# One transformer block on one core: packed matmuls in the attention, routing counts carried through TensorE, finer scatter steps, another order of work

## The chip, the core and the metric
The kernel runs on 1 core of one Trainium2 chip. The metric is the device time of one execution in microseconds (us). A core has five engines that run side by side, each with its own queue in program order: TensorE (PE, matmuls), VectorE (DVE), ScalarE (ACT), GpSimd (POOL) and SyncE (SP), which here only issues DMAs. They meet through semaphores alone.

## What is computed
An input of 2 sequences (batches) with 2048 tokens of 128 numbers passes through a gated attention block and a mixture of experts. All is float32.

```
h = layernorm(x)*(1+ca)+sa;  u = layernorm(h)*w+b
qk = silu(u@Wqk.T);  v = silu(u@Wv.T) (256 wide);  gate = silu(u@Wg.T)
quad_q, lin_q, quad_k, lin_k = rope(qk*gamma[i] + beta[i])          # 32 wide each
att = relu(quad_q@quad_k.T/64 + bias)**2                             # inside groups of 64 tokens
quad_out = att@v;  lin_kv = lin_k.T@v / n (over the whole sequence);  lin_out = lin_q@lin_kv
x = x + ga * layernorm((gate*(quad_out+lin_out))@Wo.T)
h2 = layernorm(x)*(1+cb)+sb;  logits = h2@router.T;  two experts of 8 per token
each (token, choice) gets a place in its expert's buffer (at most 1280 of them per choice)
y = gelu(h_expert@w1[e])@w2[e];  x = x + gb * sum over both choices of gate_k*y
```

## The kernel before, in words
The 4096 tokens are 8 units of 512 (units 0 to 3 are batch 0, 4 to 7 batch 1), and a unit is 4 tiles of 128 tokens. For each unit the steps are: two layer norms (`stats_x`, `root_x`, `norm_x`, `modulate_x`, `stats_u`, `root_u`, `norm_u`), a transposition (`turn_z`, `z_columns`), projections (`project_qk`, `project_a`, `project_b`), the four heads (`silu_qk`, `rotate`, `quad_k`, `turn_lin_k`, `lin_k`), the running sum of lin_kv (`lin_kv` on TensorE, `sum_lkv` on VectorE), the attention (`scores`, `square`, `attend`, `gated`), the output (`project_out`, `bias_y`, `root_y`, `norm_y`, `weigh_y`, `add_y`) and the router (`stats_x2`, `root_x2`, `norm_x2`, `turn_h`, `h_columns`, `logits`, `choose`, `places`, `rows`). `choose` finds the two experts of a token and writes a one-hot tile `oh`; `places` counts with matmuls how many tokens chose each expert up to this one; `rows` turns the counts into row numbers of the buffer `to_experts`. `attend` of a batch needs lin_kv summed over the batch's four units.

`scatter_a` and `scatter_b` then write a unit's rows to `to_experts` in memory, with one indirect DMA per tile and choice, issued by GpSimd (8 per unit, 64 in all). When a batch is routed, `totals` and `table` (VectorE) compute where each expert's rows lie, `pads` (SP) fills gaps, and the batch's 39 blocks of 128 rows are worked off, 78 in all. A block is: `load` (SP brings in the rows; for the first block of a batch SP waits here for all 32 scatters of that batch), `load_w1` (SP, four in flight), `turn_x` (transposition, TensorE), `x_columns` (ScalarE), `first` (4 matmuls), `gelu`, `second` (4 matmuls), `scale` (VectorE) and `put` (GpSimd, one indirect DMA to `from_experts`). Eight row buffers rotate, so `meta` of a block waits for the `put` eight blocks earlier to have landed. At the end `load_y`, `sum_y` and `store` fetch, add and write out.

All engines take their steps from one written-out list, `SCHEDULE` (lines 77 to 171): each engine walks the list and executes those steps that are its own, in the order of the list. So the list fixes the order of each queue, and a step whose input is late holds up all later steps of its engine.

Lines that the change and the prediction touch: memsets on GpSimd L451 to L456 and the copy of the token marks L458; `inverse_root` L466 and L469; `scatter` L479; `put` L516; `x_columns` L612; `square_relu` L710 and L718; `gated` L728; `choose` L746 to L759; `rows_of` L766 to L776; `lin_kv` L979; `scores` L987; `attend` L999 and L1001; `project_out` L1009; `logits` L1024; `places` L1034 to L1038; `turn_x` L1046; `first` L1053; `second` L1069; `load` L432.

## Time and profile before
| | us |
|---|---|
| median of 3 runs | 391.05 (386.54 to 392.16) |
| the profiled execution, its own time | 384.23 |
| its span, first to last instruction | 382.4 |

| engine | busy us | share |
|---|---|---|
| PE matmul | 305.2 | 80% |
| PE weight load | 264.5 | 69% |
| POOL | 226.2 | 59% |
| DVE | 205.4 | 54% |
| ACT | 193.7 | 51% |

Busy time counts the time in which at least one instruction of the engine is under way. The mean granted TensorE clock of the execution is 0.915 of full speed. Shares are means over very unlike stages: until about 170 us the attention, from there to 367 us the 78 blocks with the rest of batch 1's attention and routing in between, then the sums.

### The profile page before, as it was taken

The page shows a single profiled execution, that of the slowest core. Times are in us where ns is not written, and L with a number is a line of the kernel's source. Part 1 is how long each engine was busy: PE and PEld are TensorE (multiplying, and loading weights), DVE is VectorE, ACT ScalarE, POOL GpSimd, SP SyncE. Part 2 cuts the span into 40 slices and gives each one's busy share as a digit, 9 for nine tenths or more (in the row PEclk, how much of TensorE's full clock was granted, in tenths as well). Part 3 has the DMA queues.
Part 4 walks back from the last instruction along what each step waited for, and adds up shares of the span by engine and source line. Part 5 has one row for each costly group of instructions (what it writes and reads, how often), then busy time and mean ns, then how long its engine had stood idle before and what let it go on. Part 6 is the DMA issues. An engine that isn't in the chain of part 4 may idle for free.

```text
span 382.4 us, 8133 instructions
## 1 busy us (share of the span) xinstructions
PE 305.2 (80%) x2180; PEld 264.5 (69%) x2180; DVE 205.4 (54%) x875; ACT 193.7 (51%) x387; POOL 226.2 (59%) x252
## 2 busy tenths in 40 slices
PE   3048986999996979289599759999989798989930
PEld 2024553878874549279598659999989798989920
DVE  1977569598899666988836481222222122312115
ACT  2376896868669620134428432545554354545400
POOL 5787328862384277742787777776554676745430
PEclk9758999999999869879869996999999999999975
DMA  8998000000010011352355465886658977576317
GB/s 254 403 364 244 1 2 2 2 0 2 8 51 0 8 50 56 95 136 49 100 144 168 127 178 148 222 228 205 192 154 259 340 209 240 170 223 194 96 51 283
DMA packets 43178, 54.08 MB, mean 141 GB/s; under 512 B 6366, under 2 KB 27494, under 8 KB 42880
## 3 DMA queue, kind: packets, MB, share of 16 engines
q1 hardware_dynamic: 38592, 45.09, 39.3%
q0 software_dynamic: 4544, 8.47, 6.4%
q8 instruction: 21, 0.34, 0.4%
q14 instruction: 21, 0.17, 0.1%
HBM read 37.59 MB, written 16.86 MB: 142 GB/s over the span
## 4 chain that ended last, share of the span: by engine, by line
PE 51%; POOL 13%; issue 12%; DVE 11%; ACT 6%; DMA 5%; SPq 0%; POOLq 0%; ACTq 0%; DVEq 0%
PE bank L1069 16%; PE bank L1053 15%; POOL to_experts L479 7%; PE bank L966 3%; PE bank L955 3%; POOL rstd L466 3%; PE bank L960 2%; PE bank L1009 2%; PE bank L979 2%; PE bank L999 2%; PE bank L1001 2%; PE bank L1046 2%; DMA from_experts<-z,dest 2%; POOL from_experts L516 2%; DMA to_experts<-hx,target 2%
## 5 line engine op out<-in xcount | busy, mean ns | idle before, releaser
L516 POOL DMA_INDIRECT from_experts<-z,dest x78 | 75.9, 973 | 54.6 <-DVE z L837 42.5
L1069 PE MATMUL bank<-w_s,qb 128*128 x624 | 88.2, 287 | 15.8 <-ACT qb L618 5.4
L1069 PEld LDWEIGHTS bank<-w_s,qb 128*128 128x128 f32 x624 | 79.6, 200 | 18.7 <-issue 18.6
L837 DVE SCALAR_TENSOR_TENSOR z<-bank,weight,mod 128x128 f32<-128x128 f32 x78 | 27.4, 351 | 115.1 <-PE bank L1069 115.0
L479 POOL DMA_INDIRECT to_experts<-hx,target x64 | 63.8, 998 | 28.7 <-issue 18.0
L618 ACT ACTIVATE qb<-bank 128x512 f32<-128x512 f32 x78 | 46.5, 596 | 58.0 <-PE bank L1053 57.9
L466 POOL TENSOR_TENSOR rstd<-var,half 128x4 f32<-128x4 f32 x32 | 34.0, 1061 | 37.1 <-DVE var L680 36.9
L612 ACT ACTIVATE zT<-bank,turn_mod 128x128 f32<-128x128 f32 x78 | 35.6, 456 | 35.4 <-PE bank L1046 35.4
L1053 PE MATMUL bank<-zT,xn 128*128 128x128 f32 x304 | 43.4, 289 | 1.3 <-ACT zT L612 1.3
L1053 PE MATMUL bank<-zT,qa 128*128 128x128 f32 x320 | 42.4, 276 | 0.0
L1053 PEld LDWEIGHTS bank<-zT,xn 128*128 128x128 f32 x304 | 39.9, 205 | 1.7 <-ACT zT L612 1.5
L1053 PEld LDWEIGHTS bank<-zT,qa 128*128 128x128 f32 x320 | 38.9, 192 | 0.2 <-issue 0.2
L999 PE MATMUL bank<-headsT,lkv 128*128 128x128 f32 x128 | 25.4, 281 | 0.0
L1001 PE MATMUL bank<-att,v 128*128 128x128 f32 x128 | 25.0, 278 | 0.0
L1046 PE MATMUL bank<-con,xb 128*128 128x128 f32 x78 | 21.5, 276 | 3.8 <-ACT zT L612 1.9
L1009 PE MATMUL bank<-wo_s,go 128*128 128x128 f32 x128 | 17.8, 298 | 7.2 <-DVE go L728 7.2
L531 ACT ACTIVATE yn<-y,nmr,rstd 128x128 f32<-128x128 f32 x32 | 13.2, 483 | 19.0 <-POOL nmr L469 18.9
L1009 PEld LDWEIGHTS bank<-wo_s,go 128*128 128x128 f32 x128 | 16.6, 209 | 8.3 <-DVE go L728 7.9
L999 PEld LDWEIGHTS bank<-headsT,lkv 128*128 128x128 f32 x128 | 19.9, 196 | 0.0
L979 PE MATMUL bank<-v,lin_k 128*32 128x256 f32 x64 | 16.9, 412 | 3.5 <-ACT v L570 1.6
L1001 PEld LDWEIGHTS bank<-att,v 128*128 128x128 f32 x128 | 19.7, 194 | 0.0
L960 PEld LDWEIGHTS bank<-wv_s,zT 128*128 128x128 f32 x64 | 12.9, 202 | 9.6 <-issue 8.4
(145 smaller groups left out, 518.9 us busy)
## 6 DMA issues: line engine op xcount, KB each, us to landing
qa<-w SPq DMA_DIRECT2D x40, 256.0 KB
xn<-w SPq DMA_DIRECT2D x38, 256.0 KB
xb<-to_experts SPq DMA_DIRECT2D x78, 65.0 KB, 3.3
from_experts<-pad SPq DMA_DIRECT2D x1, 4096.0 KB, 23.8
X<-x SPq DMA_DIRECT2D x8, 256.0 KB, 8.9
turn<-turns SPq DMA_DIRECT2D x1, 2048.0 KB, 9.7
w_s<-w SPq DMA_DIRECT2D x1, 2048.0 KB, 14.0
v<-from_experts SPq DMA_DIRECT2D x4, 512.0 KB, 5.8
```

The costliest lines, as they stand in the source:

```text
L466: pool.tensor_tensor(rstd[:, i, u % 2, :], var[:, i, u % 2, :], half[:], ALU.pow)\
L479: pool.indirect_dma_start(out=to_experts[u // UB], out_offset=bass.IndirectOffsetOnAxis(ap=target[:, u, t, k:k + 1], axis=0), in_=hx[:, T ...
L516: pool.indirect_dma_start(out=from_experts, out_offset=bass.IndirectOffsetOnAxis(ap=dest[:, k:k + 1], axis=0), in_=yb[:, k, :], in_offset= ...
L612: act.activation(xT[:, u % 2, :], p_x[:, 0:P], ACT.Identity, bias=turn_mod[:, 0, b:b + 1], scale=turn_mod[:, 1, b:b + 1]).then_inc(xT_read ...
L618: act.activation(hid[:, u % 2, :], p_hid[u % 2][:, :], ACT.Gelu).then_inc(hid_ready, 1)
L837: dve.scalar_tensor_tensor(out=yb[:, k, :], in0=p_y[:, 0:D], scalar=weight[:, k:k + 1], in1=mod[:, b, M_GB, :], op0=ALU.mult, op1=ALU.mult ...
L999: pe.matmul(tile, lkv[:, b, P * e:P * e + P], headsT[:, u % UB, P * t:P * t + P], start=True, stop=False)
L1001: last = pe.matmul(tile, v[:, u % UB, t, P * e:P * e + P], att[:, u % 2, t, :], start=False, stop=True)
L1009: last = pe.matmul(p_wo[:, P * t:P * t + P], go[:, u % 2, e, P * t:P * t + P], wo_s[:, e, :], start=(e == 0), stop=(e == EB - 1))
L1046: pe.transpose(p_x[:, 0:P], xb[:, u % SLOTS, 0:D], ident).then_inc(x_turned, 1)
L1053: last = pe.matmul(p_hid[u % 2][:, P * f:P * f + P], w1_b[u % AHEAD][:, P * f:P * f + P], xT[:, u % 2, :], start=True, stop=True)
L1069: last = pe.matmul(p_y[:, 0:D], hid[:, u % 2, P * f:P * f + P], w2_s[:, bass.ds(e, 1), f, :].rearrange("p e d -> p (e d)"), start=(f == 0) ...
```

## The change
1. `lin_kv`: the four tiles of a unit no longer add up in one strip of 32 output rows. Each goes to a strip of its own (4 x 32 output rows); VectorE keeps the sum of all four strips (`lkv_sum`, 128 rows). A new TensorE step `fold` per batch adds the four strips with one matmul, a new VectorE step `lkv` copies the result, and `attend` waits for that.
2. `scores`: instead of 4 matmuls of 128 rows x 128 x 128 (with zeros outside the used 32 rows), 8 of 32 rows x 64 x 64, one for each group of 64 tokens, in two column halves.
3. `attend`: the lin_kv part is 4 matmuls of 256 moving columns instead of 8 of 128; the part with v is 16 matmuls with 64 rows, 128 weight columns and 64 moving columns, alternating between the row halves, instead of 8 of 128x128x128. The two row halves write to different banks.
4. `square_relu`: the squares lie compactly, 2 instructions of 128 rows instead of 4 of 64. `gated` reads and writes strided.
5. Routing: `choose` loses a cast, a reduction and an addition; the count so far is carried as the last row of `places`' own result (a copy in `rows` and a float32 matmul in `places`); `rows` has 6 instructions instead of 10, the row offset comes in through the first count.
6. GpSimd clears less at the start; the token marks are copied in a new step `marks`, later in the order.
7. Four scatter steps of one tile each (`scatter_a` to `scatter_d`) take the place of two of two tiles. The number of DMAs stays.
8. `SCHEDULE` is another order.

The diff, cut (`...` marks what is left out; of the order only the lines around the start of batch 0's blocks and around batch 1's last scatters stand here):

```diff
 SCHEDULE = """
...
-totals.0 table.0 scores.7 pads.0 root_y.4 scatter_a.3 norm_y.4 gated.5 weigh_y.4 project_out.5 add_y.4 stats_x2.4
-load_w1.0 attend.6 load_w1.1 load_w1.2 bias_y.5 root_x2.4 load_w1.3 load.0 norm_x2.4 load.1 square.7 load.2 root_y.5
-load.3 load.4 turn_x.0 norm_y.5 gated.6 load.5 turn_h.4 load.6 load.7 h_columns.4 project_out.6 weigh_y.5 x_columns.0
-add_y.5 stats_x2.5 logits.4 attend.7 choose.4 root_x2.5 lean.4 norm_x2.5 bias_y.6 turn_h.5 places.4 h_columns.5
-turn_x.1 first.0 rows.4 x_columns.1 root_y.6 turn_x.2 first.1 gelu.0 load_w1.4 load_w1.5 gated.7 scatter_b.4 logits.5
-x_columns.2 gelu.1 turn_x.3 choose.5 project_out.7 x_columns.3 norm_y.6 turn_x.4 lean.5 weigh_y.6 places.5 rows.5
-scatter_a.4 add_y.6 bias_y.7 meta.0 scatter_b.5 meta.4 second.0 load.8 stats_x2.6 load.9 first.2 load.10 gelu.2
...
-put.19 gelu.21 load_w1.25 meta.20 x_columns.23 second.20 load.28 scatter_a.7 load.29 turn_x.24 first.22 scale.20
...
+bias_y.5 scatter_d.3 weigh_y.4 totals.0 root_y.5 gated.6 scatter_b.3 norm_y.5 add_y.4 project_out.6 stats_x2.4
+attend.7 weigh_y.5 root_x2.4 table.0 scatter_c.3 norm_x2.4 pads.0 turn_h.4 h_columns.4 scatter_a.1 logits.4
+scatter_a.2 gated.7 choose.4 scatter_a.3 lean.4 load_w1.0 bias_y.6 places.4 load_w1.1 load_w1.2 load_w1.3 rows.4
+root_y.6 project_out.7 load.0 add_y.5 scatter_d.4 norm_y.6 load.1 stats_x2.5 load.2 load.3 weigh_y.6 turn_x.0 load.4
+root_x2.5 x_columns.0 load.5 bias_y.7 first.0 load.6 scatter_c.4 turn_x.1 gelu.0 load_w1.4 load.7 meta.0 add_y.6
+load.8 x_columns.1 root_y.7 norm_x2.5 turn_x.2 load.9 first.1 stats_x2.6 load.10 second.0 scatter_b.4 load_w1.5
...
+gelu.15 load_w1.19 put.13 turn_x.17 first.16 scale.14 x_columns.17 meta.16 put.14 second.15 gelu.16 load_w1.20 load.24
+turn_x.18 first.17 scale.15 root_x2.7 x_columns.18 load.25 second.16 gelu.17 load_w1.21 put.15 load.26 norm_x2.7
...
+second.32 gelu.33 load_w1.37 put.31 turn_x.35 first.34 scale.32 x_columns.35 put.32 second.33 gelu.34 load_w1.38
+scatter_c.7 turn_x.36 first.35 scale.33 x_columns.36 second.34 gelu.35 load_w1.39 meta.36 turn_x.37 first.36 scale.34
...
 pool:
-            pool.memset(qk0T[:], 0.0).then_inc(zeroed, 1)
-            pool.memset(att[:], 0.0).then_inc(zeroed, 1)
-            pool.memset(before[:, :, 0], 0.0).then_inc(zeroed, 1)
-            pool.wait_ge(const_in, 16)
-            pool.tensor_copy(hx[:, :, D], token_mark).then_inc(marked, 1)
...
-            def scatter(u, tiles_of_half):
+            def scatter(u, t):
...
+                elif step == "marks":
+                    pool.wait_ge(const_in, 16)
+                    pool.tensor_copy(hx[:, :, D], token_mark).then_inc(marked, 1)
+                    pool.tensor_copy(expert_u[:], expert_no).then_inc(experts_known, 1)
...
 square_relu:
+                dve.scalar_tensor_tensor(out=att1[:], in0=p_sc[:, 0:T * G].rearrange("p (t i) -> p t i", t=T), scalar=1.0 / G,
+                                         in1=bias_s[:, :].unsqueeze(1).to_broadcast([P, T, G]),
+                                         op0=ALU.mult, op1=ALU.add).then_inc(scores_biased, 1)
...
+                last = dve.scalar_tensor_tensor(out=att[:, u % 2], in0=att1[:], scalar=0.0, in1=att1[:],
+                                                op0=ALU.max, op1=ALU.mult)
...
 choose:
-                then_route(dve.tensor_copy(first_e[:, s], top_i[:, s, :, 0:K]))
...
-                    then_route(dve.tensor_reduce(in_unit[:], oh[:, s].rearrange("p t k e -> p k e t"), AX.X, ALU.add))
-                dve.tensor_tensor(before[:, b, i + 1], before[:, b, i], in_unit[:], ALU.add).then_inc(before_ready, 1)
 rows_of:
+                dve.tensor_copy(carry[:, u], p_count[:, T - 1]).then_inc(carry_ready, 1)
+                then_route(dve.tensor_tensor(over[:], p_count, beyond[:, b:b + 1].to_broadcast([P, T, K, E]), ALU.is_gt))
+                then_route(dve.scalar_tensor_tensor(out=over[:], in0=over[:], scalar=float(NOWHERE), in1=p_count,
+                                                    op0=ALU.mult, op1=ALU.add))
+                then_route(dve.tensor_tensor(picked[:], over[:], oh[:, s], ALU.mult))
                 then_route(dve.tensor_reduce(place[:], picked[:], AX.X, ALU.add))
+                dve.scalar_tensor_tensor(out=target[:, u], in0=place[:], scalar=-1.0, in1=place[:],
+                                         op0=ALU.mult, op1=ALU.max).then_inc(rows_ready, 1)
...
 lin_kv, fold, scores, attend:
-                        last = pe.matmul(p_lkv[QK:2 * QK, 0:H], lin_k[:, u % 2, t, :], v[:, u % UB, t, :],
-                                         start=(t == 0), stop=(t == T - 1))
+                        last = pe.matmul(p_lkv[QK * t:QK * t + QK, 0:H], lin_k[:, u % 2, t, :], v[:, u % UB, t, :],
+                                         start=True, stop=True)
+                elif step == "fold":
+                    pe.wait_ge(lkv_added, UB * (u + 1))
+                    score_bank_free()
+                    pe.matmul(p_lkv[QK:2 * QK, 0:H], fold_in, lkv_sum[:], start=True, stop=True).then_inc(lkv_folded, 1)
...
+                        for a in range(2):
+                            at = slice(P * t + G * a, P * t + G * a + G)
+                            last = pe.matmul(p_sc[G * a:G * a + G, G * t:G * t + G], qk0T[0:QK, u % UB, at],
+                                             headsT[0:QK, u % UB, at], start=True, stop=True)
...
+                    for swap in range(2):
+                        for a in range(2):
+                            e = a ^ swap
+                            pe.matmul(p_po[a][:, H * e:H * e + H].rearrange("p (t i) -> p t i", t=T), lkv[:, b, P * e:P * e + P],
+                                      by_group[:, a], start=True, stop=False)
                         for t in range(T):
+                            for a in range(2):
+                                e = a ^ swap
+                                group = slice(G * a, G * a + G)
+                                last = pe.matmul(p_po[a][:, H * e + G * t:H * e + G * t + G], v[group, u % UB, t, P * e:P * e + P],
+                                                 att[group, u % 2, t, :], start=False, stop=(t == T - 1))
...
 places:
-                    pe.matmul(per_tile, ones16[:], earlier.to_broadcast([P, T, K * E]), start=True, stop=False)
+                    pe.matmul(per_tile, last_row, earlier.to_broadcast([P, T, K * E]), start=True, stop=False)
```

## Rows read from the trace of the kernel before
**Rows 1.** Busy time by stretch: window, its length, then each engine, clock, DMA share, GB/s
```profile
118.00:170.50 52.50, 40.01 (x248) 31.98 (x248) 39.89 (x180) 18.14 (x37) 29.29 (x34) 0.84 0.21 62
170.50:236.00 65.50, 51.62 (x390) 49.09 (x391) 40.26 (x218) 28.76 (x65) 43.77 (x48) 0.87 0.46 127
236.00:281.00 45.00, 44.18 (x389) 43.45 (x388) 10.24 (x41) 23.63 (x46) 29.10 (x30) 1.00 0.71 202
281.00:367.00 86.00, 78.49 (x686) 76.79 (x684) 19.51 (x87) 41.67 (x79) 49.96 (x50) 1.00 0.67 204
```
**Rows 2.** One line of `turn_x`: durations in ns, first and last start, of 78
```profile
L1046 PE MATMUL bank<-con,xb x78: 272/273/328, 172.2 to 361.2; 128*128 128x128 f32 x78
```
**Rows 3.** ScalarE in order of time: `x_columns` of blocks 39 and 40
```profile
280.95 0.46 ACT L612 ACTIVATE zT<-bank,turn_mod 128x128 f32<-128x128 f32 x1 [0.41 <-PE bank L1046]
282.84 0.46 ACT L612 ACTIVATE zT<-bank,turn_mod 128x128 f32<-128x128 f32 x1 [0.41 <-PE bank L1046]
```
**Rows 4.** GpSimd in order of time: scatters of batch 0, then of batch 1
```profile
131.50 1.04 POOL L479 DMA_INDIRECT to_experts<-hx,target  x1 [6.39 <-DVE target L776]
...
163.46 1.25 POOL L479 DMA_INDIRECT to_experts<-hx,target  x1 [0.30 <-issue]
...
182.46 1.03 POOL L479 DMA_INDIRECT to_experts<-hx,target  x1 [0.94 <-DVE target L776]
...
252.97 0.97 POOL L479 DMA_INDIRECT to_experts<-hx,target  x1 [0.30 <-issue]
```
**Rows 5.** SyncE's queue in order of time: the first loads of blocks
```profile
170.46 4.48 SPq L432 DMA_DIRECT2D xb<-to_experts  x8
```
**Rows 6.** TensorE in order of time: `second` where it had to wait longest
```profile
189.47 2.07 PE L1069 MATMUL bank<-w_s,qb 128*128 x8 [3.74 <-DVE y L734]
...
229.62 2.07 PE L1069 MATMUL bank<-w_s,qb 128*128 x8 [3.03 <-DVE z L837]
```
**Rows 7.** TensorE in order of time: start, duration; `attend` 86.75 to 90.32, `logits`, `lin_kv`
```profile
86.75 0.39 PE L999 MATMUL bank<-headsT,lkv 128*128 128x128 f32 x2
...
90.32 0.60 PE L972 MATMUL bank<-con,headsT 128*128 128x128 f32 x4
...
94.70 0.95 PE L1024 MATMUL bank<-wr_s,h2T 128*128 128x8 f32 x8
95.51 2.03 PE L1009 MATMUL bank<-wo_s,go 128*128 128x128 f32 x16
97.47 1.91 PE L979 MATMUL bank<-v,lin_k 128*32 128x256 f32 x8
99.31 0.20 PE L1034 MATMUL bank<-before,ones 128*128 128x64 bf16 x1
```
**Rows 8.** Weight loads by shape: busy us, mean ns of one
```profile
L1001 PEld LDWEIGHTS bank<-att,v 128*128 128x128 f32 x128 | 19.7, 194 | 0.0
L979 PEld LDWEIGHTS bank<-v,lin_k 128*32 128x32 f32 x64 | 6.8, 117 | 11.1 <-issue 4.7 <-ACT v L570 1.8
```
**Rows 9.** GpSimd in order of time: the start
```profile
7.78 0.24 POOL L458 COPY hx<-con 128x32 f32<-128x32 f32 x1 [3.45 <-DMA con<-consts]
8.09 1.04 POOL L466 TENSOR_TENSOR rstd<-var,half 128x4 f32<-128x4 f32 x1
9.21 0.20 POOL L469 TENSOR_TENSOR nmr<-minus,rstd 128x4 f32<-128x4 f32 x1
```
**Rows 10.** VectorE in order of time: the variance that the first root needs
```profile
7.17 0.16 DVE L680 TENSOR_SCALAR var<-mv 128x4 f32<-128x4 f32 x1
```
**Rows 11.** VectorE's groups by shape: busy us, mean ns of one
```profile
L710 DVE SCALAR_TENSOR_TENSOR att<-bank,bias_s 64x256 f32<-64x256 f32 x16 | 6.7, 418 | 1.4 <-PE bank L987 1.3
L758 DVE TENSOR_REDUCE in_unit<-oh 128x16 bf16<-128x64 bf16 x8 | 2.1, 264 | 0.3
```
**Rows 12.** DMA issues of the page: KB each, median us to landing
```profile
xb<-to_experts SPq DMA_DIRECT2D x78, 65.0 KB, 3.3
to_experts<-hx,target POOLq DMA_INDIRECT x64, 2.3
```

More of the change, by code:

```diff
@@ L113 @@
-load.14 norm_x2.6 second.4 load_w1.9 scatter_a.5 turn_x.7 first.6 scale.4 load.15 gelu.5 norm_y.7 turn_h.6 load_w1.10
-second.5 x_columns.7 weigh_y.7 gelu.6 turn_x.8 first.7 add_y.7 h_columns.6 scale.5 x_columns.8 logits.6 load_w1.11
-put.1 gelu.7 stats_x2.7 second.6 put.2 choose.6 turn_x.9 first.8 x_columns.9 put.3 turn_x.10 gelu.8 load_w1.12 lean.6
-x_columns.10 root_x2.7 scale.6 places.6 second.7 rows.6 put.4 norm_x2.7 turn_x.11 first.9 put.5 gelu.9 load_w1.13
-turn_h.7 scale.7 x_columns.11 scatter_b.6 h_columns.7 meta.8 turn_x.12 second.8 load.16 load.17 logits.7 scale.8
@@ new lines @@
+quad_k.5 turn_lin_k.5 sum_lkv.4 root_x2.0 silu_qk.6 bias_y.3 scores.5 square.5 root_y.3 project_a.5 lin_k.5 norm_x2.0
+rotate.6 gate_a.5 turn_h.0 bias_a.5 turn_lin_k.6 quad_k.6 project_b.5 h_columns.0 add_y.1 stats_x2.1 norm_y.3 logits.0
+root_x2.1 lin_k.6 weigh_y.3 gate_b.5 turn_z.7 bias_b.5 project_a.6 z_columns.7 choose.0 silu_v.5 project_qk.7 gate_a.6
+bias_a.6 lean.0 norm_x2.1 add_y.2 places.0 stats_x2.2 lin_kv.5 silu_qk.7 project_b.6 rows.0 root_x2.2 bias_b.6
+scatter_d.0 sum_lkv.5 silu_v.6 rotate.7 turn_h.1 h_columns.1 gate_b.6 logits.1 scatter_c.0 add_y.3 quad_k.7
@@ new lines @@
+project_a.7 norm_x2.2 stats_x2.3 scatter_b.0 turn_lin_k.7 bias_a.7 gate_a.7 turn_h.2 lin_k.7 choose.1 project_b.7
+h_columns.2 root_x2.3 lean.1 lin_kv.6 gate_b.7 bias_b.7 places.1 sum_lkv.6 scatter_a.0 silu_v.7 rows.1 norm_x2.3
+lin_kv.7 logits.2 sum_lkv.7 scatter_d.1 turn_h.3 choose.2 h_columns.3 fold.1 lean.2 scatter_b.1 lkv.1 places.2
+attend.4 rows.2 scatter_d.2 logits.3 gated.4 scores.6 scatter_c.1 project_out.4 square.6 choose.3 attend.5 scatter_b.2
+lean.3 bias_y.4 places.3 scatter_c.2 scores.7 gated.5 square.7 project_out.5 root_y.4 rows.3 attend.6 norm_y.4
@@ new lines @@
+load.8 x_columns.1 root_y.7 norm_x2.5 turn_x.2 load.9 first.1 stats_x2.6 load.10 second.0 scatter_b.4 load_w1.5
+x_columns.2 meta.4 gelu.1 turn_h.5 scale.0 turn_x.3 first.2 h_columns.5 load.11 x_columns.3 logits.5 gelu.2 load_w1.6
+put.0 norm_y.7 second.1 choose.5 scatter_a.4 turn_x.4 first.3 load.12 x_columns.4 lean.5 turn_x.5 gelu.3 scale.1
+places.5 load.13 weigh_y.7 x_columns.5 second.2 load_w1.7 put.1 rows.5 first.4 root_x2.6 scale.2 turn_x.6 gelu.4
+load_w1.8 add_y.7 second.3 load.14 x_columns.6 put.2 stats_x2.7 norm_x2.6 first.5 scatter_d.5 turn_x.7 load_w1.9
@@ new lines @@
+scale.3 gelu.5 turn_h.6 load.15 second.4 x_columns.7 h_columns.6 logits.6 scale.4 put.3 first.6 choose.6 put.4
+second.5 gelu.6 load_w1.10 lean.6 scatter_c.5 turn_x.8 first.7 x_columns.8 scale.5 second.6 gelu.7 load_w1.11 places.6
+scale.6 put.5 turn_x.9 first.8 meta.8 x_columns.9 rows.6 load.16 second.7 put.6 gelu.8 load.17 turn_x.10 first.9
+load_w1.12 scale.7 x_columns.10 scatter_d.6 second.8 gelu.9 load_w1.13 load.18 turn_x.11 first.10 scale.8 x_columns.11
+load.19 second.9 put.7 gelu.10 load_w1.14 turn_x.12 first.11 scale.9 x_columns.12 put.8 second.10 gelu.11 load_w1.15
@@ new lines @@
+turn_x.19 first.18 scale.16 load.27 put.16 second.17 load_w1.22 x_columns.19 gelu.18 turn_h.7 scatter_c.6 scale.17
+turn_x.20 first.19 x_columns.20 h_columns.7 second.18 load_w1.23 gelu.19 logits.7 scale.18 put.17 meta.20 turn_x.21
+first.20 choose.7 load.28 x_columns.21 put.18 second.19 gelu.20 load_w1.24 scatter_b.5 load.29 lean.7 turn_x.22
+first.21 scale.19 x_columns.22 load.30 second.20 gelu.21 load_w1.25 places.7 scale.20 put.19 turn_x.23 first.22 rows.7
+x_columns.23 load.31 second.21 put.20 gelu.22 load_w1.26 totals.1 turn_x.24 scale.21 first.23 x_columns.24 table.1
@@ L251, in build @@
         over = sb("over", [P, T, K, E])
-        far = sb("far", [P, T, K])
-        side = sb("side", [P, T, K])
-        base = sb("base", [P, T, K])
         target = sb("target", [P, U, T, K], U32)
```

273 lines of the change are left out of this document (123 added, 150 removed).

## The prediction
> **What bounds the kernel now.** I read the busy time by stretch first, then the order of time on each engine, to find who waits for whom. The last stretch, from 281 us, is batch 1's blocks: TensorE is busy 78.5 of 86 us at full clock and nothing else is near that [rows 1]. Block 39, the first of batch 1, reaches ScalarE at 280.95 and the blocks then follow 1.89 apart [rows 3]; with longer steps in between, the 38 transpositions from 280.6 to 361.2 come at 2.12 each [rows 2, 3]. After block 39 the rest takes 382.4 - 281.0 = 101.4 us, and no part of the change touches it. So the span is the time at which block 39 gets its turn on TensorE, plus 101.4.
>
> Before that point the kernel isn't bound by TensorE alone. Batch 0's blocks begin at 172.2 [rows 2], and block 39 comes 108.8 us later. TensorE's work in between is 38 x 2.12 = 80.6 for the blocks, plus what the old order still leaves of batch 1: one `attend` (3.57), two `project_out` (97.47 - 95.51, less the wait, some 1.8 each), four `turn_h` (4 x 0.44) and four `logits` (4 x 0.81) [rows 7], 12.2 in all. That is 92.8, so 16 us are lost. They lie before 236: there TensorE is busy 51.6 of 65.5 us, at a mean clock of 0.87, while from 236 on it is busy 44.2 of 45 at 1.00 [rows 1]. The long waits say what for: the first `second`, at 189.47, waits 3.74 us for VectorE's addition in `bias_y`, and the clock is at its lower level, 1.2 GHz, after it (8 matmuls in 1.9 instead of 0.9 us); at 229.62 one waits 3.03 us for `scale` [rows 6]. VectorE had the routing of units 4 and 5 and the output of 6 and 7 ahead of `second.0` in the list, 15 steps; GpSimd stood idle from 164.7 to 182.5 and then had 32 scatters and 20 puts back to back until 253.9 [rows 4], at 1.27 each (0.97 and 0.30 between).
>
> **The change part by part.**
>
> *The order after batch 0's scatters.* This is the large term. The new list puts all of `attend` and `project_out` ahead of block 0 and only four VectorE steps between `turn_x.0` and `second.0`, and it does the routing of units 5 to 7 between blocks, `scatter_c.7`, the last, behind `put.32` instead of `put.19`. Two bounds for block 39's turn:
> - TensorE: 172.2 + 80.6 + three times `turn_h` and `logits` (3 x 1.25 = 3.8) = 256.6.
> - GpSimd: counted in the list from `load.0` to the last scatter there are 16 scatter steps (32 DMAs), 33 puts and 4 `root` steps. 65 x 1.27 + 4 x 1.3 [rows 4, 9] = 87.8. From the end of batch 0's scatters at 164.7 that gives 252.5 if it never waits. Then 2.3 to land, 0.6 to issue and 3.3 to load [rows 5, 12]: 258.7. If it waits as long as before (253.9 - 164.7 = 89.2 for 52 DMAs and 6 roots, 73.8 of work, so 15.4 idle), 274.
>
> GpSimd's is the later one. Nearer to which end? Its waits before came from routing results that were late (`target` at 182.46 [rows 4]), and the new list has unit 4 routed before `load.0`; but puts wait for blocks that follow at 1.9 or more. I take a third of the idle time, 5.3, and 264. While SP waits there, `load_w1.42` and all later loads stand behind it; block 39's own weights were issued ahead.
>
> *Up to the first load.* SP's first load is at 170.46 [rows 5], after the last scatter at 163.46. From the second unit's scatter at 131.50 GpSimd was almost full [rows 4], so this point moves only if routing results come earlier or the work on GpSimd's queue changes. In the new list unit 0 is routed later, and 24 scatters still follow `rows.1`, now with `root_y.4`, `root_y.5` and `root_x2.4` in front of the last ones: these pull the output of batch 1's first unit into the path. VectorE has less to do up to `rows.1`: `square` falls from four instructions of 0.42 to two per unit, saving 0.84 x 4, and `choose` by three small ones (0.26 for the reduction) [rows 11], 0.6 x 2. TensorE saves in `lin_kv`. I take -1, between -5 (all of that saving counts) and +8 (the chain through `root_x2.4` is late).
>
> *lin_kv.* 8 instructions take 1.84 us (97.47 to 99.31 [rows 7]), each 0.23 for 256 columns. Four strips side by side give 0.46 at best, 1.84 at worst. I take 0.6 and so 8 x 1.24 = 10 us less on TensorE. `fold` adds twice a matmul of 0.46 plus a copy of 0.4 and two handovers, 1.0 each, on the way to `attend`.
>
> *scores.* 8 instructions at 0.11, 0.89 per unit; now 16 of 64 columns, 0.44 to 1.8 (if each costs the 0.10 of `logits`, 0.81 for 8 [rows 7]). I take 0.7.
>
> *attend.* 32 instructions took 3.57 us, 0.111 each [rows 7]. The part with lin_kv is now 8 of 256 columns, 8 x 0.23 = 1.84. The part with v is 32 instructions of 64 columns, each behind a load of 128 weight columns. What such a load costs is seen in `logits`: 8 moving columns, and still 0.101 per instruction [rows 7]. So 3.2 us if the loads of the two row halves queue up, 1.6 if they overlap, 0.9 if only the columns count. I take 1.6 and 0.3 for changes of shape: 3.7, no gain; bounds 2.7 and 5.5. The Trainium skill speaks against this part: "TensorE: Matmul & The Clock Gate", section "LDWEIGHTS", says that a load is timed by its columns, whatever its rows. The trace agrees as far as columns go: 194 ns with 128, 117 with 32 [rows 8]; no row shows fewer weight rows. By that rule alone, with loads in a queue, `attend` would take 5.0; by "TensorEngine Tiling (Array Packing)", section "Tiling Modes", different tiles load side by side, which gives 3.4 before the drain that it asks for at each change of mode.
>
> *Where this lies.* TensorE saves about 10 + 1.5 - 1 - 1 = 9 us, but nearly all of it before 170, where the next point is set by GpSimd; it is in the -1 above.
>
> *places.* The carried count adds a float32 weight load, 2 x 0.10, to each unit's `places`: 0.2, hidden behind VectorE's copy, or 8 x 0.2 = 1.6 if it isn't. `rows` loses four small instructions, 0.6.
>
> *Start.* The first root at 8.09 stood behind the copy of the marks, which waited for a DMA until 7.78 [rows 9]. Its input was there at 7.33 [rows 10], so -0.7; 0 if the DMA for `mod_gates` is next.
>
> **Sum.** 264 - 1 - 0.7 + 101.4 = 363.7 span, 365.5 with the 1.8 around it, against 384.2: 18.7 us less. The profiled execution was 6.8 faster than the median of the runs. I add that back, and since some small stalls never appear in such a sum I take 2 us off the gain: 391.05 - 17 = **374 us**.
>
> **The rivals.**
> 1. *Strips without overlap, and GpSimd waiting as before.* `attend` at 5.5 and `scores` at 1.8 put 2.8 us per unit more on TensorE; of these three or four units lie on the way to the first load, +8. Block 39 at 274 + 8 = 282: no gain, 391 to 393. For it: weight loads set the pace in `logits`. Against: `lin_kv` and VectorE still save. Alone, without GpSimd's waits, it gives 382.
> 2. *Slower: the clock.* After each wait in the stretch to 236 TensorE was at 1.2 GHz for some microseconds [rows 1, 6]. If GpSimd sets the pace of blocks, each block brings a short wait, and the strips keep less of the array at work. With a share s of the 84 us of work at 1.2 GHz, block 39 comes at 172.2 + 84(1+s) + 6; it decides against the change by over 2% from 289, that is s = 0.32. At s = 0.45 the result is 404. Against it: the stretch before had 0.87 with the longer waits.
> 3. *All of the order's gain and more.* GpSimd never waits and the first load comes 5 earlier: 254 + 101 gives 363 as a median.
> 4. *The order moves nothing, since VectorE's and ScalarE's chains for units 5 to 7 now delay blocks by as much*: 386 to 391.
>
> **How the numbers follow.** My case (366 to 382) 0.53, rival 3 0.14, rival 1 0.13, rival 4 0.11, rival 2 0.09. About 2% of 391, 8 us, can be told from no change: faster than 383.2 has 0.53 + 0.14, and 0.01 from rival 1's milder form, 0.68; within 2% 0.23; slower 0.09. The range runs from 362 (rival 3) to 390, which leaves out rival 2 and half of rival 1.
>
> **What would show it.** Right: block 39's `x_columns` at 260 to 268; GpSimd without a gap over 2 us from 165 to 255; the first `second` within 4 us of the first `turn_x`; the mean clock from 170 to 236 at 0.95 or more. `lin_kv` under 0.8 us, `attend` 3.4 to 4.0. Wrong: the first load later than 175, or block 39 with TensorE idle for its rows by over 5 us; or `attend` at 5 us, which would mean that loads queue up.

## The result and the profile after

The changed kernel takes 399.9 us as a median (395.3 to 400.7, 4 runs), the kernel before beside it 389.6 (386.5 to 392.2, 4 runs). The ratio is 1.025, with an interval of [1.015, 1.035]: slower, where I forecast 374; whether by more than 2% the interval leaves open. The profiled execution of after has a span of 393.1 us at a mean granted clock of 0.898; that of before had 382.4 and 0.915.

I cut both spans at three points: SyncE's first load of a block, block 0's and block 39's `x_columns`, and the end.

```
                     first load  block 0  block 39    span   stages: to 0 / 0 to 39 / 39 to the end
before                   170.5    173.8     281.0    382.4          173.8 / 107.2 / 101.4
forecast                 168.8       -      262.3    363.7              - /     - / 101.4
after                    185.8    188.6     283.2    393.1          188.6 /  94.7 / 109.9
```

The first stage is 15 us longer, the middle one 12.5 shorter, the last 8.5 longer. Busy time by stretch, after, in the windows of [rows 1] (window, length, then PE, PEld, DVE, ACT, POOL, clock, DMA share, GB/s):

```profile
118.00:170.50 52.50, 47.10 (x325) 35.70 (x325) 32.85 (x157) 19.87 (x41) 29.68 (x33) 0.80 0.10 32
170.50:236.00 65.50, 54.69 (x440) 51.94 (x441) 33.91 (x176) 33.98 (x73) 48.35 (x54) 0.87 0.64 171
236.00:281.00 45.00, 40.16 (x344) 39.39 (x342) 17.14 (x78) 19.83 (x39) 34.12 (x36) 0.96 0.66 182
281.00:367.00 86.00, 71.08 (x592) 68.38 (x593) 18.83 (x80) 36.57 (x71) 43.71 (x44) 0.98 0.67 200
```

TensorE is busier before 170 and has 7.4 us less work done in the last window. GpSimd in order of time, after (to set beside [rows 4]), and SyncE's first load ([rows 5]):

```profile
136.60 0.97 POOL L479 DMA_INDIRECT to_experts<-hx,target  x1 [0.30 <-issue]
...
156.07 1.04 POOL L467 TENSOR_TENSOR rstd<-var,half 128x4 f32<-128x4 f32 x1 [4.34 <-DVE var L682]
...
162.81 1.04 POOL L479 DMA_INDIRECT to_experts<-hx,target  x1 [5.42 <-DVE target L769]
...
181.04 0.97 POOL L479 DMA_INDIRECT to_experts<-hx,target  x1 [0.31 <-issue]
...
275.37 0.97 POOL L479 DMA_INDIRECT to_experts<-hx,target  x1 [0.30 <-issue]
```
```profile
185.81 4.55 SPq L438 DMA_DIRECT2D xb<-to_experts  x6
```

Batch 0's last scatter starts at 181.04 instead of 163.46. Ahead of unit 3's scatters GpSimd first does `root_y.4` (late: 4.3 us idle) and then waits 5.4 us for `target`. From 182 to 275 it has no gap over 2.0 us, and its last scatter of batch 1 is at 275.4. TensorE around the points of the sum (to [rows 6, 2, 3]): batch 1's `attend.4`, the start of block 0, block 39, and two waits of the last stage:

```profile
139.23 2.05 PE L1006 MATMUL bank<-headsT,lkv 128*128 128x256 f32 x4
141.22 1.97 PE L1012 MATMUL bank<-att,v 64*128 64x64 f32 x16
143.12 2.07 PE L1006 MATMUL bank<-headsT,lkv 128*128 128x256 f32 x4
145.12 1.97 PE L1012 MATMUL bank<-att,v 64*128 64x64 f32 x16
147.03 1.87 PE L1035 MATMUL bank<-wr_s,h2T 128*128 128x8 f32 x8
...
188.04 0.47 PE L1059 MATMUL bank<-con,xb 128*128 128x128 f32 x1 [4.67 <-DMA xb<-to_experts]
...
194.23 1.91 PE L1082 MATMUL bank<-w_s,qb 128*128 x8
...
282.85 0.33 PE L1059 MATMUL bank<-con,xb 128*128 128x128 f32 x1 [2.02 <-DMA xb<-to_experts]
...
310.59 1.15 PE L1082 MATMUL bank<-w_s,qb 128*128 x8 [2.72 <-issue]
...
329.77 2.07 PE L1082 MATMUL bank<-w_s,qb 128*128 x8 [3.05 <-issue]
```
```profile
283.22 0.46 ACT L614 ACTIVATE zT<-bank,turn_mod 128x128 f32<-128x128 f32 x1 [2.65 <-PE bank L1059]
```

Here are the sizes that I had forecast, at the full clock (to [rows 7, 8]): `attend` (79.47 to 83.56), `scores`, `lin_kv`, each with the line that follows it, and then the weight loads of `attend`'s part with v (busy us, mean ns):

```profile
43.92 0.64 PE L979 MATMUL bank<-v,lin_k 128*32 128x256 f32 x8
44.49 1.12 PE L955 MATMUL bank<-zT,wg_s 128*128 128x512 f32 x2
...
79.47 1.03 PE L1006 MATMUL bank<-headsT,lkv 128*128 128x256 f32 x4
80.42 1.11 PE L1012 MATMUL bank<-att,v 64*128 64x64 f32 x16
81.46 1.13 PE L1006 MATMUL bank<-headsT,lkv 128*128 128x256 f32 x4
82.52 1.11 PE L1012 MATMUL bank<-att,v 64*128 64x64 f32 x16
83.56 2.05 PE L1020 MATMUL bank<-wo_s,go 128*128 128x128 f32 x16
...
92.53 0.68 PE L993 MATMUL bank<-headsT,qk0T 32*64 32x64 f32 x16
93.14 1.98 PE L966 MATMUL bank<-zT,wqk_s 128*128 128x512 f32 x4
```
```profile
L1012 PEld LDWEIGHTS bank<-att,v 64*128 64x128 f32 x256 | 17.3, 206 | 6.3 <-issue 6.3
```

`lin_kv` takes 0.57 us, `scores` 0.61, `attend` 4.09, its part with v 1.04 for 16 instructions.

### The profile page after: what moved, and what is told of

Its sections match the earlier page's. It is cut to its first block, busy times and chain, and to the rows that moved or that the text cites. A ratio compares the mean times of both kernels' runs of the same rounds, so it can differ in the third digit from the quotient of the medians.

```text
span 393.1 us, 8379 instructions
## 1 busy us (share of the span) xinstructions
PE 308.6 (79%) x2322; PEld 260.5 (66%) x2322; DVE 194.5 (49%) x809; ACT 193.0 (49%) x387; POOL 223.0 (57%) x250
## 4 chain that ended last, share of the span: by engine, by line
PE 63%; DVE 11%; issue 8%; ACT 7%; DMA 6%; POOL 3%; SPq 1%; POOLq 0%; DVEq 0%; ACTq 0%
PE bank L1082 17%; PE bank L1066 17%; PE bank L1006 4%; PE bank L1012 4%; PE bank L955 4%; PE bank L1020 3%; PE bank L960 3%; PE bank L966 3%; PE bank L1059 2%; DMA to_experts<-hx,target 2%; PE bank L1035 2%; DVE stats L676 2%; DMA gate<-from_experts 2%; POOL to_experts L479 1%; PE bank L1027 1%
## 5 line engine op out<-in xcount | busy, mean ns | idle before, releaser
L1066 PE MATMUL bank<-zT,qa 128*128 128x128 f32 x320 | 45.7, 290 | 0.5 <-ACT zT L614 0.5
L1066 PE MATMUL bank<-zT,xn 128*128 128x128 f32 x304 | 40.6, 276 | 3.2 <-ACT zT L614 3.2
L1066 PEld LDWEIGHTS bank<-zT,qa 128*128 128x128 f32 x320 | 42.2, 206 | 1.0 <-ACT zT L614 0.8
L1066 PEld LDWEIGHTS bank<-zT,xn 128*128 128x128 f32 x304 | 37.0, 192 | 3.9 <-ACT zT L614 3.8
L1012 PEld LDWEIGHTS bank<-att,v 64*128 64x128 f32 x256 | 17.3, 206 | 6.3 <-issue 6.3
L1006 PE MATMUL bank<-headsT,lkv 128*128 128x256 f32 x64 | 20.4, 447 | 1.2 <-DVE lkv L869 0.9
L955 PE MATMUL bank<-zT,wg_s 128*128 128x512 f32 x32 | 19.2, 684 | 2.7 <-ACT gate L568 1.6
L1020 PE MATMUL bank<-wo_s,go 128*128 128x128 f32 x128 | 19.4, 315 | 1.4 <-DVE go L727 1.4
L1012 PE MATMUL bank<-att,v 64*128 64x64 f32 x256 | 19.6, 298 | 0.0
L949 PE MATMUL bank<-con,z 128*128 128x128 f32 x32 | 6.1, 320 | 16.6 <-ACT z L533 16.4
```

The costliest lines, as they stand in the source:

```text
L955: pe.matmul(p_gate[:, :], wg_s[:, P * e:P * e + P], zT[:, u % 2, :], start=True, stop=True)\
L1006: pe.matmul(p_po[a][:, H * e:H * e + H].rearrange("p (t i) -> p t i", t=T), lkv[:, b, P * e:P * e + P], by_group[:, a], start=True, stop=F ...
L1012: last = pe.matmul(p_po[a][:, H * e + G * t:H * e + G * t + G], v[group, u % UB, t, P * e:P * e + P], att[group, u % 2, t, :], start=False ...
L1020: last = pe.matmul(p_wo[:, P * t:P * t + P], go[:, u % 2, e, P * t:P * t + P], wo_s[:, e, :], start=(e == 0), stop=(e == EB - 1))
L1066: last = pe.matmul(p_hid[u % 2][:, P * f:P * f + P], w1_b[u % AHEAD][:, P * f:P * f + P], xT[:, u % 2, :], start=True, stop=True)
```

## The experiments

Every time is a median; a ratio is against runs of the kernel before on the same chip (medians 387.4 to 388.5).

**Order and code apart.** e1 is the changed code in the order of before; e2 the code before in the new order.

```
 e1: SCHEDULE
-(new order)
+(order of before; scatter_a -> scatter_b scatter_a, scatter_b -> scatter_d scatter_c,
+ fold and lkv ahead of attend.0 and .4, marks.0 behind modulate_x.1)
 e2: SCHEDULE
-(order of before)
+(new order, without fold, lkv, marks; scatter steps of one tile)
```

> All of the change's code, in the order of before (the new steps put in where they fit). Theory 1, the order is at fault: batch 0's scatters end early again, the first block load comes at 165 to 170 us as before (170.5) and not at 185.8, the blocks behind it go as before, and the whole is 378 to 388 us, 1 to 3% faster than before. Theory 2, the strips are at fault, because attend in row strips leaves TensorE at its lower clock: the first load comes at 175 us or later also in this order, and the whole is at 392 us or more.

> The code of before in the new order, with one-tile scatter steps. Theory 1: the first block load at 182 us or later, the whole 395 to 405 us. Theory 2: the clock stays at its upper level from 138 to 156 us, the first load comes by 175 us and the whole is 372 to 382 us, since the shorter stretch from there to batch 1's first block (94.8 instead of 108.4 us) stays.

e1: 398.3 us, 1.030 [1.023, 1.038]; e2: 410.5 us, 1.058 [1.047, 1.069], slower than either of its theories had it. Neither half is a gain alone. Stages: e1 182.2 / 112.0 / 101.6, e2 198.5 / 96.1 / 113.3. So the order lengthens the first and last stages and shortens the middle one, with either code; and the code lengthens the first by 8 us in the old order, though it shortens it by 10 in the new one.

**The attention back to before, and a splice.** e3 is the changed kernel, with `scores`, the square, `attend` and `gated` as before. e4 is the changed code with the old order up to the first load, the new one up to the first load of shared rows (about block 39) and the old one behind it.

> The changed kernel in its new order, with scores, square, attend and gated as before (full-array matmuls); lin_kv in strips, the routing and the order stay. Theory 1: no better than the changed kernel, 395 to 402 us, first load at 183 us or later. Theory 2: attend.4 takes 3.6 us instead of 7.8 since the clock is up again, first load at 172 to 178 us, whole 383 to 390 us.

> The changed kernel's code with an order put together from both: the order of before up to the first block load, then the new one up to the fetch of the results of batch 0, then the order of before for the rest. Theory 1: first load at 165 to 170 us, batch 1's first block 95 to 105 us later, then about 102 us: 368 to 378 us. Theory 2: the first load stays late, 385 us or more.

e3: 398.1 us, 1.030 [1.019, 1.040]; e4: 397.7, 1.028 [1.019, 1.038]. e3 has block 39 2.2 us earlier than after (281.1), but a last stage that is 4.6 longer, so the old attention alone gives no clear gain in the new order. e4 fits neither of its theories and says two things. Its first load is at 175.5, but block 0 comes at 198.8 and block 39 at 294.4: the middle is short (95.6) only because the new order does all of batch 1's attention ahead of block 0. That work is moved, not saved. And its last stage is 102.2, with the old order; e3 has 114.5 with the new one.

**One strip at a time, in the old order.** e5 is e1 with `scores` and attention as before; e6, e7 and e8 are the kernel before with one part changed.

```
 e6 attend, square, gated
-  last = pe.matmul(tile, v[:, u % UB, t, ...], att[:, u % 2, t, :], start=False, stop=True)
+  last = pe.matmul(p_po[a][...], v[group, u % UB, t, ...], att[group, u % 2, t, :], ...)
 e7 scores
-  for t in range(T):            128 rows x 128 x 128
+  for t in range(T):
+      for a in range(2):        32 rows x 64 x 64, p_sc[G * a:G * a + G, G * t:G * t + G]
 e8 lin_kv
-  p_lkv[QK:2 * QK, 0:H], start=(t == 0), stop=(t == T - 1)
+  p_lkv[QK * t:QK * t + QK, 0:H], start=True, stop=True     and the steps fold and lkv
```

> The changed code in the order of before, with scores, square, attend and gated as before; lin_kv in strips, the routing and the shorter start stay. Theory A, the strips of attend (64 rows, 64 moving columns) keep TensorE at 1.2 GHz once it has fallen there: without them the clock from 140 to 160 us is back at 0.9 or more (0.58 with them in this order), the first block load comes by 168 us and the whole is 374 to 384 us. Theory B, any shortening of TensorE's work brings the clock down, because waits take its place: lin_kv in strips does that too, the clock from 40 to 80 us stays near 0.8, and the whole is at 388 us or more.

> The kernel and order of before with attend alone changed to the new form (lin_kv part in 256 columns, part with v in row strips; square writes compactly, gated is strided). Theory A: attend.4 at 7 to 8 us at the lower clock instead of 3.6, clock of 140 to 160 us below 0.75, whole 392 to 400 us. Theory B: attend takes 4.1 instead of 3.6 us, 4 us more in all, of which half counts: 386 to 392 us, clock as before (0.92).

> The kernel and order of before with scores alone in strips (and the first half of square in one instruction of 128 rows). Theory A: no more than 1% off, 384 to 392 us, clock as before. Theory B: the 0.3 us that each scores step saves come back as waits, also no change in time, but the clock from 40 to 80 us falls below 0.95.

> The kernel and order of before with lin_kv alone in four strips, with fold and lkv added. Theory A: 1.2 us less per unit on TensorE, 2 us more before attend.0 and attend.4, whole 382 to 390 us. Theory B: the clock from 40 to 80 us falls from 1.00 to 0.8 to 0.9 and the whole is 390 to 398 us.

e5 1.005 [1.000, 1.009]; e6 0.999 [0.994, 1.003]; e7 0.988 [0.979, 0.996]; e8 1.002 [0.997, 1.007]. Singly nothing costs, and the sum would be -1%; together it is +3%. The new routing, the finer scatter steps and the later `marks`, which e1 and e5 have as well, were not run alone. e5 is slower than its theory A had it (389.5 instead of 374 to 384), at a clock of 0.83 from 140 to 160.

**Which pair it takes.** e13 is e1 with `attend`, square and `gated` as before; e14 is e1 with `scores` as before; e16 the kernel before with `lin_kv` and `scores` in strips.

> The changed code in the order of before, with attend, its square and gated as before (scores and lin_kv stay in strips). e1 (all strips) was 398.3 us, e5 (scores and attend as before) 389.5. Theory A (it takes all three light steps together to lose the clock; attention on v in row strips is the dearest of them): 387 to 391, granted clock at 140-160 over 0.8. Rival (scores in strips beside lin_kv in strips is enough to lose it): 395 to 399.

> The changed code in the order of before, with scores as before (lin_kv and attend stay in strips). Theory A (attend in strips beside lin_kv in strips loses the clock, and scores do little): 394 to 399, clock at 140-160 under 0.7. Rival (scores in strips are the missing link): 387 to 391.

> The kernel before with lin_kv and scores in strips and nothing else (alone they were 1.0017 and 0.988). If their effects add: 383 to 387. If light steps in a row lose the clock: 390 to 396.

e13: 385.7 us, 0.995 [0.992, 0.999]; e14: 394.7, 1.019 [1.009, 1.029]; e16: 384.3, 0.995 [0.992, 0.999]. So it is `attend` in strips, beside the other changes, and not `scores`. Which of those others it needs beside it is open: `attend` and `lin_kv` in strips alone were not run. The clock from 140 to 160 us did not come out as the theories had it, 0.76 in e13 (over 0.8 expected) and 0.74 in e14 (under 0.7). From e1 to e13 the median falls by 12.6, the profiled span by 12.3. TensorE in order of time, first e1, then e9b (below), the same code up to here:

```profile
63.72 0.64 PE L979 MATMUL bank<-v,lin_k 128*32 128x256 f32 x8 [1.45 <-ACT v L572]
65.83 1.11 PE L949 MATMUL bank<-con,z 128*128 128x128 f32 x4 [1.47 <-ACT z L533]
66.87 1.06 PE L985 MATMUL bank<-lkv_sum,con 128*32 128x256 f32 x2
68.44 2.07 PE L1006 MATMUL bank<-headsT,lkv 128*128 128x256 f32 x4 [0.51 <-DVE lkv L869]
70.45 1.97 PE L1012 MATMUL bank<-att,v 64*128 64x64 f32 x16
...
81.62 1.12 PE L1006 MATMUL bank<-headsT,lkv 128*128 128x256 f32 x4
```
```profile
63.69 0.64 PE L985 MATMUL bank<-v,lin_k 128*32 128x256 f32 x8 [1.45 <-ACT v L572]
65.80 0.66 PE L955 MATMUL bank<-con,z 128*128 128x128 f32 x4 [1.48 <-ACT z L533]
66.39 0.62 PE L991 MATMUL bank<-lkv_sum,con 128*32 128x256 f32 x2
67.52 1.13 PE L1012 MATMUL bank<-headsT,lkv 128*128 128x256 f32 x4 [0.51 <-DVE lkv L869]
68.58 1.11 PE L1018 MATMUL bank<-att,v 64*128 64x64 f32 x16
...
75.06 1.03 PE L1012 MATMUL bank<-headsT,lkv 128*128 128x256 f32 x4
```

The two agree to 0.03 us up to 65.8. By then e1's clock has fallen to 1.2 GHz (the four instructions at 65.83 take 1.11 us, in e9b 0.66), and through the whole `attend.0`, 7.9 us without a pause, it stays there; `attend.1` starts 6.6 us later than in e9b. Windows of TensorE around it, e1 and then e13, in the columns of [rows 1]:

```profile
66.00:78.00 12.00, 11.49 (x66) 8.27 (x67) 2.04 (x6) 5.31 (x13) 7.78 (x9) 0.50 0.00 1
138.00:160.00 22.00, 18.96 (x129) 15.16 (x129) 8.42 (x48) 3.05 (x6) 16.16 (x17) 0.62 0.17 53
```
```profile
66.00:78.00 12.00, 10.43 (x73) 8.80 (x74) 4.34 (x21) 7.10 (x17) 9.06 (x11) 0.72 0.00 1
138.00:160.00 22.00, 16.86 (x130) 15.64 (x130) 11.83 (x58) 1.85 (x5) 16.20 (x18) 0.73 0.19 58
```

In e13 the clock falls as well, but comes back within `attend` in its old form (5.4 us for `attend.0`, 6.8 for `.4`, against 7.9 and 7.9). From its start to the next unit's that is 4.5 us less in batch 0 and 3.2 in batch 1, 7.7 of the 12.3, with `attend`'s own growth in these two in it. 2.7 more lie in the middle stage and 0.6 in the last; the 1.3 left in the first are no more than what `attend` grew by in the other units, 0.5 each. e6 enters both at the full clock, and its strips cost nothing.

The other traces bear this out, though not without exception. Where the clock was low at the start of `attend.0` or `.4`, or fell in its first half microsecond, the old form took 4.6 to 6.8 us and was back at the full clock 1.7 to 6.2 us after its start, 13 times out of 13 (in e2, e3, e5, e7, e8, e13, e15, e16 and e18). The new form took 7.5 to 7.9 us, all of it at 1.2 GHz but for the start of e14's `.4`, in nine of 11 cases (after, e1, e4, e11, e12, e14); in e10 and e9b it was back after 1.7 and 2.5 us and took 5.1 and 5.4.

**Filling the holes.** e9b and e17 are e1 with full matmuls that nothing reads, in the waits ahead of `attend`: 19 in batch 1 (e9b), 44 in both (e17).

```
+  if (step, u) in FILL:
+      score_bank_free()
+      for _ in range(FILL[step, u]):
+          pe.matmul(p_sc[:, 0:P], ident, ident, start=True, stop=True)
```

> The changed code in the order of before (the run e1: 398.3 us, first load 174.6, granted clock 0.58 at 140-160, attend.4 7.8 us long), with 19 full 128x128 matmuls that nothing reads put ahead of scores.5 (8), logits.3 (6), fold.1 (2) and attend.4 (3), before their waits for data. Theory A (the low clock follows the holes and the light, narrow work that the strips leave on TensorE): the clock at 140-160 is 0.9 or more, attend.4 takes 4.0 to 4.4 us, the first load of a block is at 170 to 172 and the whole at 390 to 394. Rival (the fall is set by something else, such as the total work done before it): the clock at 140-160 stays under 0.75, attend.4 over 6 us, and the 2 us of added work come on top: 398 to 401.

> The changed code in the order of before (e1, 398.3 us), with 44 full 128x128 matmuls that nothing reads: in the holes ahead of attend.0 (before project_b.3, lin_kv.3, turn_z.4 and attend.0) and, as in e9b, in those ahead of attend.4. In e1 the granted clock is 0.50 from 66 to 78 us and again from 144 to 160. Theory A (the holes and light steps ahead of the fold let the clock fall, and attend in strips, once entered at 1.2 GHz, stays there): attend.0 takes 4.1 to 4.4 us instead of 7.8, the first scatter starts at 102 to 104 instead of 108.5, and the whole is 386 to 391. Rival (the clock falls whatever stands there): the clock at 66 to 78 stays at 0.5, and the whole is 397 to 401.

e9b: 394.3 us, but 385.4 to 400.6 over 4 runs, too far apart for a ratio. With filler its `attend.4` took 5.4 us, and the clock from 140 to 160 was 0.78: between theory A and its rival, with the first load at 169.9 as theory A said. Its batch 0 has no filler and ran at the full clock in the profiled execution, where e1's did not. So the same code in the same order can keep the clock or lose it; e1 and e9b ran on different chips, and whether it hangs on the chip or on the single execution is not shown. e17: 397.1 us, 1.024 [1.016, 1.032], a miss. Its `attend.0` and `.4` take 4.2 us at a clock of 1.00, as theory A says, but the first scatter is at 107.0 and not at 102 to 104. The filler waits for VectorE's sum (3.4 us at 57.5), and `attend.0` starts 4.3 us later than in e1. The profiled span is 391.7, against 395.8. So the clock can be held, but what that gives is mostly spent again. That the clock explains 7.7 us of e1 rests on the traces, not on a kernel that got them back.

**The last stage.** e10 is the changed kernel with the old order from the first load of shared rows on. TensorE's part of it around block 47:

```
-second.46 turn_x.49 first.48 turn_x.50 second.47 first.49
+second.46 turn_x.49 first.48 second.47 turn_x.50 first.49
```

> The changed kernel with its new order up to the load of the first shared rows (load_y.0, about block 39) and the order of before after that. Theory A (the last stage got longer by the new order alone: a second with its register read stands ahead of a first at blocks 48 to 60): the last stage is 80.5 to 82 us instead of 88.4, the first is unchanged at 186 to 189, the whole 391 to 394. Rival (the last stage is longer since more of it is left over by the stage before): 86 to 89, the whole 398 to 401.

e10: 387.8 us, 0.999 [0.995, 1.003]. Its last stage is 103.1 instead of 109.9, and the whole is faster than theory A had it (391 to 394). Block 0 comes at 184.6 instead of 188.6, with the same code and the same order up to there; the difference is in the clock, 0.94 instead of 0.61 from 140 to 160. What TensorE waited for in the last stage (total, times, longest): after (283 to 372 us), then e10 (280 to 362 us).

```profile
PE bank L1082 <- issue: 5.8, 2, 3.0
PE bank L1082 <- ACT qb L620: 3.2, 3, 1.3
```
```profile
PE bank L1082 <- ACT qb L620: 5.5, 5, 1.3
PE bank L1066 <- ACT zT L614: 1.9, 2, 1.4
```

The two waits of 2.72 and 3.05 us stand before `second.47` and `second.55`, the blocks at which TensorE reads eight expert numbers into registers. The new order puts a `turn_x` between `first` and this step. With the old one the wait is shorter; `second.47` in before, then in e10:

```profile
304.59 1.15 PE L1069 MATMUL bank<-w_s,qb 128*128 x8 [0.94 <-ACT qb L618]
```
```profile
304.98 1.15 PE L1082 MATMUL bank<-w_s,qb 128*128 x8 [0.74 <-ACT qb L620]
```

Before `second.55` it is 1.17 and 1.18. In the four traces with the new order here (after, e2, e3, e11) these waits are 2.6 to 3.1 us, in the 16 with the old one 0.7 to 2.1. From after to e10 that makes 3.9 of the last stage's 6.8 us. No run moves the `turn_x` alone, so its part is argued from the traces.

**Routing first.** e11 pulls unit 3's routing ahead in the new order, and puts the roots behind batch 0's scatters and unit 4's routing behind block 0; e12 adds the old tail. e15 is e10 with `attend`, square and `gated` as before; e18 is e15 with unit 3's `logits` to `totals` ahead of `attend.5` and `.6`, and all else in its place.

> The changed kernel with its new order, in which the routing of unit 3 (logits, choose, places, rows, totals, table, pads) goes ahead of attend.4's successors, the roots of units 4 and 5 stand behind batch 0's last scatter on GpSimd, and unit 4's routing behind the first block. Theory A (the first stage got longer since the routing stands behind attend.4, .5 and .6): batch 0's last scatter is at 164 to 170 instead of 181, the first load of a block at 170 to 176, the whole 385 to 392. Rival 1 (the low clock at 138 to 155 is what costs, and stays): the last scatter at 173 to 178, first load 178 to 182, the whole 392 to 397. Rival 2 (what is taken out ahead of block 0 comes back behind it): the first load at 170 to 176, but block 39 no earlier than 282 and the whole 398 to 402.

> Both of the above: routing first, and the order of before after the load of the first shared rows. If the two effects add: 378 to 386, faster than both kernels. If block 39 is held at 282 by the work that must be done before it: 390 to 394.

> e10 (new order up to block 39, the order of before behind it: 387.8 us) with attend, square and gated as before. If the attention on v in strips costs by the clock alone, as in the order of before: 382 to 386, faster than both kernels. If block 39 is set by GpSimd's run of indirect DMAs, which starts behind batch 0's last scatter: no change, 386 to 390.

> e15 (380.6 us: new order up to block 39, the order of before behind it, attend as before), in which unit 3's logits, choose, places and rows go ahead of attend.5 and the totals, table and pads ahead of attend.6, with the rest in its place. If block 39 hangs on GpSimd's run of indirect DMAs and that on batch 0's last scatter: the last scatter at 168 to 171 instead of 175.2, block 39 at 270 to 272 instead of 274.9, the whole 376 to 379. Rival (the attention that it pushes back delays batch 1's scatters by as much): block 39 at 274 to 278, the whole 380 to 384.

e11: 416.1 us, 1.070 [1.062, 1.079]; e12: 407.3, 1.047 [1.038, 1.056]; both far outside. The last scatter came at 170.3, but block 0 only at 193.8, since I had left its `turn_x` behind all of the attention (of which `attend.4` and `.5` took 7.9 us each, at 1.2 GHz), and unit 4's routing, now late, left GpSimd without scatters until

```profile
207.01 1.04 POOL L479 DMA_INDIRECT to_experts<-hx,target  x1 [8.81 <-DVE target L769]
```

so that block 39 came at 302.9. **e15: 380.6 us, 0.982 [0.974, 0.990], faster than both kernels** and than I had expected of it. e18: 389.9, 1.001 [0.995, 1.006], a miss: `root_x2.4` stands ahead of the scatters on GpSimd, and what it reads came later, with the routing now before it on VectorE. Batch 0's last scatter moved by 7 us the wrong way, and block 39 with it (282.5, against 274.9):

```profile
166.54 1.41 POOL L468 TENSOR_TENSOR rstd<-var,half 128x4 f32<-128x4 f32 x1 [7.74 <-DVE var L683]
...
182.14 0.97 POOL L480 DMA_INDIRECT to_experts<-hx,target  x1 [0.30 <-issue]
```

From the start of batch 0's last scatter to block 39 it is 102.2 us in after, 103.0 in e2, 101.2 in e3, 103.7 in e10, 99.7 in e15 and 100.4 in e18. The one follows the other, while the scatter moves by 16 us. In e4, e11 and e12 it is more (124.6 to 134.1), since batch 1's scatters began later there; but in all nine kernels with the new middle, these three too, block 39 comes 6.8 to 8.2 us behind GpSimd's last scatter, and with the old middle 26.7 to 28.3.

## Why the prediction was wrong

The forecast's span, 363.7, misses the profiled 393.1 by 29.4: 17.0 up to the first load, 3.9 from there to block 39, 8.5 behind it.

- **"Up to the first load", -1 between -5 and +8: the step that failed.** It is +15.3, outside its bounds. I had named the mechanism (roots on the way, unit 0 routed later) and priced it as if VectorE's and TensorE's savings paid for it. On GpSimd's queue batch 0's last scatter is 17.6 us later. Unit 1's first one starts at 136.60 instead of 131.50, as unit 0's eight now stand right ahead of it: 5.1. Of the other 12.5, 9.8 are the two waits ahead of unit 3's scatters, and the rest is two more roots. The longer wait is for unit 3's counts, and I didn't follow TensorE's own list to them: `places.3`, which stood behind `attend.4` alone, now has `project_out.4` and `attend.5` ahead of it too. It starts 11.1 us later, before and after:

```profile
147.50 0.19 PE L1034 MATMUL bank<-before,ones 128*128 128x64 bf16 x1
```
```profile
158.61 0.43 PE L1047 MATMUL bank<-carry,con 128*128 128x64 f32 x2
```

  In e15, with `attend` as before, it starts at 151.48: 4.0 us come with the order, and 7.1 with `attend` in strips and the lower clock. (`totals.0`, a TensorE step too, now has `attend.6` ahead of it and starts at 166.06; it does not decide here, as the `table` that follows from it was done by 176.5, ahead of the last scatter.) The order does it without those strips: e2, with the code before, has its first load at 196.1, e15 at 178.5; e10, with strips but little low clock, at 181.7. After's profiled execution has some 4 us of low clock on top (188.6 against e10's 184.6).
- **"After block 39 ... no part of the change touches it": wrong too, +8.5.** The change replaced the whole list, and I compared it only up to batch 1's last scatter. e10 shows it: 103.1, with the median back at that of before. Of the 8.5 that the sum left out, 3.7 are the longer waits before `second.47` and `second.55`; the rest is not taken apart.
- **Block 39 from GpSimd's queue: right in kind and size, from the wrong start.** From the end of batch 0's scatters to block 39 I had 99.3 us (164.7 to 264); after has 101.2 (182.0 to 283.2), with `turn_x.39` waiting for its rows as its line says. TensorE's bound was lower, as I said. e18 shows the link by a move in the wrong direction.
- **That 16 us lost in the middle could be saved** was half of an error. The middle stage did shrink by 12.5, but e4, which did the same with an earlier first load, put them ahead of block 0. Block 39 is at 281 to 284 in before, e3, e6, e7, e13, e16 and after; only e10 (279.6) and e15 (274.9) are below.
- **`lin_kv`, `scores`**: 0.57 and 0.61 for a forecast 0.6 and 0.7. **`attend`**: 4.1, I had 3.7. The part with v is 2 x 1.04 = 2.1, between my 1.6 (loads overlap) and 3.2 (they queue), nearer to overlap. A load of 64 rows still takes 206 ns in the records, like 194 for 128 rows, so what the Trainium skill's page "TensorE: Matmul & The Clock Gate", section "LDWEIGHTS", says of rows holds for a single load. But 16 of them pass in 1.04 us, so the 5.0 that I derived with loads in a queue does not hold. It agrees with what the Trainium skill's page "TensorEngine Tiling (Array Packing)", section "Tiling Modes", says, that different tiles load side by side. **Start**: 0, not -0.7: the first `turn_z` is at 23.61, before at 23.48.
- **TensorE's saving, put at nearly nothing by me, was worse than nothing.** Rival 2 had the clock, but between blocks and from 172 on; there it was 0.87, as before. It fell in the attention phase, around the light `lin_kv` and the waits for `fold`. I had looked at the clock only where blocks ran. e14 and e13 price it with `attend`'s own growth: 1.019 with, 0.995 without. (The 404 us that I gave for a share of 0.45 is a slip: by the same sum it is 410.)
- **Signatures**: `second.0` came 6.2 us after `turn_x.0` (I wanted 4), the clock from 170 to 236 was 0.87 (0.95), block 39 at 283 (260 to 268): wrong. `attend` at 4.1 (3.4 to 4.0): just outside. `lin_kv` under 0.8, and GpSimd without gaps once batch 0 was scattered: right. The first load later than 175 was named as what would make it wrong.

Together: from after (399.9) the old tail gives 12 (e10, of which the profiled execution shows 6.8 in the last stage and 3.9 in the first), `attend` in its old form 7 more (e15; the profiled spans differ by 3.5). What is left of the change is worth 1.8%. Open: why e10's median falls by more than its last stage. The 3.9 don't explain it: the profiled execution was the fastest of ten and had a mean clock of 0.927, while the other nine had 0.883 to 0.919, after's five 0.882 to 0.900. Open too is where in an execution the clock falls and how often, since I have one trace of each kernel; and whether the middle's 2.7 us between e1 and e13 is `attend` too.

## What to carry to other kernels

When an order is replaced, walk each queue's list from end to end, past the point where the change is meant to act, and price for each result that someone waits for what now stands before it. Work moved ahead of a point is a gain only if that point was waiting for something else. And when light steps take the place of heavy ones next to waits, look at the clock in the phase where they run: their saving may be less than what the slower clock costs the steps behind them.
